# Layer 0 of a two-layer graph attention kernel centred on a quarter's maximum, with the later quarters of d made inside the first supertile

## The chip, the cores and the metric

The kernel runs on one core of a Trainium2 chip. The metric is the device time of one execution in microseconds (us), the median of the runs shown; lower is better. The engines are named as in the profile: PE (TensorE; PEld is its weight load), DVE (VectorE), ACT (ScalarE), POOL (GpSimd) and SP (SyncE). Each runs its own queue of instructions in order, and they wait for one another through semaphores.

## The reference

Two graph attention layers over 4096 nodes with 64 features and one 0/1 adjacency matrix of int32, each with a residual and a layer norm:

```python
def layer0(h, adj, a):                       # slope 0.01
    e = (h @ a[:64, 0])[:, None] + (h @ a[64:, 0])[None, :]
    e = jnp.where(e > 0, e, 0.01 * e)
    e = jnp.where(adj > 0, e, -9e15)
    return jax.nn.softmax(e, axis=1) @ h
...
x = _layernorm(x + layer0(x, adj, L0_gnn_a))
x = _layernorm(x + layer1(x, adj, L1_gnn_W, L1_gnn_a))   # on Wh = x @ W, slope 0.2, elu at the end
```

## The kernel before, in words

Write s = h·a1 for the rows and d = h·a2 for the columns of the matrix. The exponential of a leaky sum is one of two products: where s + d > 0 it is exp(s)·exp(d), elsewhere exp(slope·s)·exp(slope·d). So no 4096x4096 exponential is taken. ACT compares s + d with zero (`compare`, a Sign of four times 128x512), DVE turns the signs and the adjacency bits into two 0/1 masks (`negative` and `positive`, both bitwise on uint16), and PE multiplies each mask by the features weighted with exp(d - m) or exp(slope·(d - m)) (`products`, on `wmov`). The number m, the maximum of d, is taken off before the exponential so that it stays small; any m serves that keeps the differences within -40 and +20, which the kernel tests at its end.

The work goes in two layers of 8 supertiles (q, 512 rows each) of 8 steps (k, 512 columns each). Steps are counted here through the layers, so step 8 is k = 0 of the second supertile and step 9 its k = 1. In a step each engine has its part: ACT `compare` (L610), DVE `negative` (L749), `positive` (L760) and `extract` (L678: the bits of the next step's adjacency, which PE has transposed, from PSUM to SBUF), PE 32 matmuls, then `between()` in the middle of the step (transposes of the adjacency two steps ahead, L1084, and single pieces of other work), then 32 more. ACT has four buffers for its signs, DVE two for the positive masks.

Adjacency comes by POOL's DMA queue in four pieces for a supertile (`load_adj`); the very first piece comes in two halves (L448, L449). x comes in four quarters on ACT's queue (`x_landed[0..3]`).

The prologue makes s of the first supertile and d of all four quarters on DVE (`times` L848 and `sum_d` L856), takes the maximum of all 32 columns of d (`find_max`, L686), spreads it over the partitions through PE and back (`turn_stat`, `spread_max`, `spread_stat`, `take_max`), and centres d (`centre`, L697). PE also transposes W (L1177) and multiplies it by layer 1's a (L1180), into the bank `tb` that the adjacency transposes use afterwards; ACT copies the transposed W (L542), and DVE puts the product into `proj` (L876).

In the first supertile of layer 0 every step also makes the weights of one group of columns: POOL `multiply` (L297), DVE `weigh` (L735 and L738: what is left of float32 after two bf16 parts), ACT `keep_parts` (L566). PE's products of a step wait for the weights of that group; those of the later supertiles find them ready.

The queues are written out by hand: what stands in `body` of each engine is its order.

Of the kernel before, what the change touches and what calls it, by code (L numbers as in the profile page):

```python
# [5 lines left out]
P = 128  # L6
N = 4096
F = 64
NQ = 8
TI = 4  # L10
# [41 lines left out]
def fast_attention(nc, x, adj, a0, w1, a1, x1_dram, out, flag, stored):  # L52
# [7 lines left out]
    with ExitStack() as ctx:  # L60
# [55 lines left out]
        wt = xout[0:F, :, :].rearrange("p t d -> p (t d)")[:, 0:P]  # L116
# [161 lines left out]
        def multiply(eng, ops, layer, g):  # L278
# [3 lines left out]
            if layer == 1:  # L282

                eng.wait_ge(grp_set, 3 * (g + 1))
                eng.wait_ge(b_set, 4 if g < EARLY else 2 * (g - EARLY) + 6)
# [141 lines left out]
        def _(pool):  # L427
# [28 lines left out]
            for i in range(2):  # L456
                nc.gpsimd.tensor_copy(proj[i * F:(i + 1) * F, i, 0:F], wl1[i * F:(i + 1) * F, :]).then_inc(proj_low, 1)
                pool.wait_ge(proj_low, i + 1)

            pool.wait_ge(a_landed, 16)  # L460
            pool.wait_ge(x_landed[1], 16)
            nc.gpsimd.tensor_tensor(s_prod[:, TI:half], x_chunks[:, TI:half],
                                    att0[:, 0, :].unsqueeze(1).broadcast_to([P, half - TI, F]), ALU.mult)\
                .then_inc(s_next, 1)

            pool.wait_ge(val_set, 2)
            pool.wait_ge(ones_col, 1)
            pool.wait_ge(b_set, 2)
# [61 lines left out]
        def _(act):  # L530
# [4 lines left out]
            act.wait_ge(x_landed[0], 16)  # L535
            act.wait_ge(x_landed[1], 16)
            nc.scalar.copy(val[:, 0:half, 0:F], x_chunks[:, 0:half]).then_inc(val_set, 1)
            act.wait_ge(x_landed[2], 16)
            act.wait_ge(x_landed[3], 16)
            nc.scalar.copy(val[:, half:, 0:F], x_chunks[:, half:]).then_inc(val_set, 1)  # L540
            act.wait_ge(wt_turned, 1)
            nc.scalar.copy(wt[:, :], tb[0:F, 0, :]).then_inc(wt_copied, 1)  # L542
# [71 lines left out]
            def body(layer, q):  # L614
                done = before(layer, q)
                for k in range(KB):
                    if layer == 1 and is_first(q) and k == KB - 1:

                        exps_of_d(1, NB * (EARLY + 1), NB * KB, 3)
# [10 lines left out]
                    if layer == 0 and is_second(q) and k == KB - 1:  # L630
                        exps_of_s(0, 2, NQ)

                    if layer == 0 and is_last(q):
                        if k == 2:
                            exps_of_d(1, 0, NB * EARLY, 1)
                        if k >= 5:
                            keep_parts(1, k - 5)
                    if layer == 1 and is_first(q):
                        if k == 1:
                            exps_of_d(1, NB * EARLY, NB * (EARLY + 1), 2)  # L640
# [23 lines left out]
        def _(dve):  # L664
# [47 lines left out]
            def sum_s(q0, q1, sums):  # L712

                dve.wait_ge(s_next, 1)
# [97 lines left out]
            def find_limits(layer):  # L812

                dve.wait_ge(dcen_set, 4 if layer else 1)
# [43 lines left out]
            dve.wait_ge(x_landed[0], 16)  # L858
            times(0, piece, 1, d_prod).then_inc(d_mult, 1)
            times(0, TI, 0, s_prod).then_inc(s_first, 1)  # L860
            sum_d(0)
            dve.wait_ge(s_first, 1)
            nc.vector.tensor_reduce(scol[:, 0, 0, :], s_prod[:, 0:TI], AX.X, ALU.add).then_inc(s_set, 1)
            dve.wait_ge(s_set, 1)
            set_scur(0, 0, 0)
            for h in range(1, XP):
# [3 lines left out]
            dve.wait_ge(d_set, XP)  # L870
            find_max(0, KB * NB)

            dve.wait_ge(proj_zero, 1)
            dve.wait_ge(wa_ready, 1)
            for i in range(2):
# [690 lines left out]
```

## Time and profile before

| what | value |
|---|---|
| median of 3 runs | 456.08 us (455.73 to 457.12) |
| the profiled execution's own time | 455.49 us |
| its span on the core | 453.5 us |
| busy share of the span: PE, DVE, ACT, POOL | 91%, 84%, 85%, 54% |
| chain of work that ended last: PE's products | 59% |

The span is what the engines' records cover; the execution takes 2 us more around it. The chain of work that ended last is followed back from the last instruction to what released it, so its rows say which engine set the pace in a stretch.

### The profile page before, as it was taken

Reading aid. Unit: us, or ns where it says so; the run is one execution under the profiler, and the core shown is the slowest. Engines: PE = TensorE matmul, PEld = TensorE weight load, DVE = VectorE, ACT = ScalarE, POOL = GpSimd, SP = SyncE. Lnnn points to the kernel's source line nnn. Section 1 sums busy time; section 2 is a strip of 40 time slices with the busy share of each in tenths; the row PEclk is TensorE's granted clock in tenths of the full one; section 3 lists DMA queues with packets and bytes.
Section 4 is the critical chain, followed back from the end, with each engine's and each line's share of the span. In section 5 each row is a group of like instructions: output and inputs, shape, how many; then the busy total and the mean of one; then the engine's idle time right before and its main releaser. Section 6 shows DMA issues by size and latency. Waiting matters only on the chain.

```text
span 453.5 us, 11805 instructions
## 1 busy us (share of the span) xinstructions
PE 413.9 (91%) x4484; PEld 402.7 (89%) x4484; DVE 381.5 (84%) x691; ACT 384.2 (85%) x582; POOL 245.4 (54%) x289
## 2 busy tenths in 40 slices
PE   1699899999999999999978959999999999999980
PEld 1588899999999999999968958999999999999870
DVE  4799897888888798888899957989898988888974
ACT  4897997969799797988798579999999999999830
POOL 6433362755627374481853113749595959595930
PEclk9999999999999999999989988999999999999995
DMA  6999979898998979978000000000000000000000
GB/s 122 101 107 104 88 62 93 71 100 78 85 88 74 99 58 100 86 71 86 3 13 2 11 14 2 1 25 1 25 2 25 0 23 1 23 1 25 1 25 14
DMA packets 22476, 21.66 MB, mean 48 GB/s; under 512 B 1312, under 2 KB 22432, under 8 KB 22432
## 3 DMA queue, kind: packets, MB, share of 16 engines
q0 software_dynamic: 17424, 16.78, 42.5%
q1 hardware_dynamic: 3920, 3.25, 2.2%
q10 hardware_dynamic: 1088, 1.05, 0.7%
q8 instruction: 28, 0.46, 0.4%
q14 instruction: 16, 0.13, 0.1%
HBM read 69.30 MB, written 2.10 MB: 157 GB/s over the span
## 4 chain that ended last, share of the span: by engine, by line
PE 65%; DVE 20%; issue 7%; ACT 5%; POOL 1%; DMA 1%; DVEq 0%; POOLq 0%
PE acc L1154 59%; PE tb L1084 4%; DVE neg L749 4%; DVE pos L760 4%; ACT neg L610 4%; DVE mask_t L678 2%; DVE scr L775 1%; DVE split L735 1%; PE srcb L1094 1%; DMA mask_t<-in_x 1%; DVE odd L671 1%; DVE mask_t L735 1%; ACT wmov L566 1%; DVE mask_t L848 1%; PE pg L1128 1%
## 5 line engine op out<-in xcount | busy, mean ns | idle before, releaser
L1154 PE MATMUL acc<-wmov,pos 128*128 128x195 bf16 x2048 | 368.3, 250 | 15.1 <-DVE pos L760 12.1
L1154 PE MATMUL acc<-wmov,neg 128*128 128x195 bf16 x2048 | 368.3, 251 | 0.0
L610 ACT ACTIVATE neg<-srcb,dcol 128x512 int8<-128x512 f32 x512 | 357.2, 919 | 5.2 <-PE acc L1154 4.9
L1154 PEld LDWEIGHTS acc<-wmov,pos 128*128 128x128 fp8e4 x2048 | 203.3, 99 | 21.5 <-DVE pos L760 17.2
L1154 PEld LDWEIGHTS acc<-wmov,neg 128*128 128x128 fp8e4 x2048 | 202.4, 99 | 2.8 <-issue 1.3
L760 DVE TENSOR_TENSOR pos<-neg,mask_t 128x1024 uint16<-128x1024 uint16 x128 | 105.6, 825 | 18.8 <-PE acc L1154 6.9
L749 DVE TENSOR_TENSOR neg<-neg,mask_t 128x1024 uint16<-128x1024 uint16 x128 | 101.9, 796 | 13.9 <-ACT neg L610 10.1
L444 POOL DMA_DIRECT2D enc<-in_adj x31 | 24.8, 799 | 67.7 <-PE tb L1084 65.8
L678 DVE TENSOR_SCALAR mask_t<-tb 128x512 uint32<-128x512 uint32 (+1 forms) x64 | 43.8, 684 | 13.2 <-PE tb L1084 12.8
L1084 PE MATMUL tb<-ident,enc 128*128 128x128 f32 x256 | 40.3, 282 | 1.5 <-DMA enc<-in_adj 1.4
L671 DVE SCALAR_TENSOR_TENSOR odd<-mask_t,odd 128x1024 uint32<-128x1024 uint32 x32 | 40.5, 1264 | 0.0
L310 POOL TENSOR_TENSOR scr<-scr,acol 128x260 f32<-128x260 f32 x14 | 13.3, 951 | 39.7 <-DVE scr L775 39.7
L775 DVE TENSOR_REDUCE scr<-acc 128x130 f32<-128x390 f32 x60 | 29.8, 555 | 3.5 <-PE acc L1154 1.8
L1084 PEld LDWEIGHTS tb<-ident,enc 128*128 128x128 f32 x256 | 29.6, 145 | 2.2 <-DMA enc<-in_adj 2.0
L372 POOL TENSOR_TENSOR small<-small 128x4 f32<-128x4 f32 x14 | 20.9, 1495 | 1.2
L369 POOL TENSOR_SCALAR small<-mv 128x4 f32<-128x4 f32 x14 | 8.4, 601 | 22.6 <-DVE mv L793 22.4
L312 POOL TENSOR_TENSOR scr<-scr,acol 128x260 f32<-128x260 f32 x14 | 14.5, 1034 | 0.0
L331 POOL TENSOR_TENSOR scr<-scr 128x256 f32<-128x256 f32 x14 | 13.8, 986 | 1.1
L386 POOL TENSOR_TENSOR xout<-scr,small 128x256 f32<-128x256 f32 x14 | 13.7, 978 | 1.1
L315 POOL TENSOR_TENSOR scr<-scr 128x260 f32<-128x260 f32 x14 | 13.5, 965 | 1.1
L297 POOL TENSOR_TENSOR enc<-val,bcol 128x520 f32<-128x520 f32 x3 | 3.5, 1173 | 17.8 <-ACT bcol L549 11.9
L575 ACT COPY xt<-pg 128x256 f32<-128x256 f32 x6 | 2.2, 368 | 11.8 <-PE pg L1120 11.8
(134 smaller groups left out, 280.2 us busy)
## 6 DMA issues: line engine op xcount, KB each, us to landing
enc<-in_adj POOLq DMA_DIRECT2D x31, 512.0 KB, 8.4
mask_t<-in_x ACTq DMA_DIRECT2D x4, 256.0 KB, 5.1
x_rows<-xout SPq DMA_DIRECT2D x8, 128.0 KB, 3.8
resid<-x_rows SPq DMA_DIRECT2D x8, 128.0 KB, 2.1
out<-xout SPq DMA_DIRECT2D x8, 128.0 KB, 1.7
enc<-in_adj POOLq DMA_DIRECT2D x2, 256.0 KB, 7.9
resid<-in_a SPq DMA_DIRECT2D x1, 64.0 KB, 4.0
resid<-in_w SPq DMA_DIRECT2D x2, 16.0 KB, 4.0
```

The costliest lines, as they stand in the source:

```text
L312: ops.tensor_tensor(tmp, part[:, :, 1, :], wide(acol[:, layer, 1, q, :], FD), ALU.mult)\
L331: ops.tensor_tensor(numf, numf, tmpf, ALU.add).then_inc(done, 1)
L372: ops.tensor_tensor(rstd, var, mhalf, ALU.pow).then_inc(done, 1)
L444: nc.gpsimd.dma_start(enc8[:, u, :, :], adj_v[q, u]).then_inc(adj_landed[u], 16)
L610: ins = nc.scalar.activation(neg[:, k % SR, :, b], srcb[:, q % 2, :], ACT.Sign, bias=dcol[:, layer, c:c + 1])
L671: nc.vector.scalar_tensor_tensor(odd[:, :], mask_pairs[:, n, :], NOT_BINARY, odd[:, :], ALU.bitwise_and, ALU.bitwise_or).then_inc(looked, 1)
L678: nc.vector.tensor_scalar(mask_t[:, q, k, :, :], tb[:, :, :].bitcast(U32), WORD, None, ALU.bitwise_and).then_inc(masked, 1)
L749: nc.vector.tensor_tensor(neg16[:, k % SR, :], neg16[:, k % SR, :], bits, ALU.bitwise_and)\
L760: nc.vector.tensor_tensor(pos16[:, k % MR, :], neg16[:, k % SR, :], bits, ALU.bitwise_xor)\
L775: nc.vector.tensor_reduce(part[:, t, :, :], acc[t][:, 0:2 * WC].rearrange("p (s r c) -> p s c r", s=2, r=SPLIT), AX.X, ALU.add).then_inc(a ...
L1084: ins = nc.tensor.transpose(tb[:, t, :], enc[:, k // KP, t, k % KP * P:(k % KP + 1) * P], ident[:, :])
L1154: ins = nc.tensor.matmul(acc[t][:, side * WC:(side + 1) * WC], m[:, t * P:(t + 1) * P, b], wmov[:, c, side * WC:(side + 1) * WC], start=fi ...
```

## The change

1. `centre` takes off the maximum of the first quarter of d alone (`find_max(0, piece)`). The second quarter of d is still made in the prologue, but behind `find_max`; the third and fourth are made by DVE in steps 0 and 2 of the first supertile, with their `centre`, and their exponentials are taken by ACT in steps 2 and 4.
2. The first half piece of adjacency no longer waits for the first quarter of x.
3. ACT loads its function table ahead of x by a small copy, and copies x into `val` by quarters: two in the prologue, two behind the exponentials of step 0.
4. POOL makes the products for s of one supertile ahead of the weights, the rest behind them; its `multiply` of group 1 no longer waits for `positive` of step 0.
5. The transpose of W and its product with a move from the prologue into `between()` of steps 9 and 10, into the bank `pg`; the ACT copy between the two stands behind `compare` of step 9, and DVE's copies into `proj` in step 11.

```diff
@@ multiply
-            elif g:
-                eng.wait_ge(poss, max(g - 1, 1))
+            elif g > 1:
+                eng.wait_ge(poss, g - 1)
@@ gpsimd
-            pool.wait_ge(x_landed[0], 16)
             cut = P * NB
             nc.gpsimd.dma_start(enc8[:, 0, :, 0:cut], adj_v[0, 0][:, :, 0:cut]).then_inc(adj_first, 16)
+            pool.wait_ge(x_landed[0], 16)
             nc.gpsimd.dma_start(enc8[:, 0, :, cut:], adj_v[0, 0][:, :, cut:]).then_inc(adj_landed[0], 16)
             pool.wait_ge(x_landed[2], 16)
             for u in range(1, NU):
...
             pool.wait_ge(a_landed, 16)
+            products_for_s(TI, 2 * TI)
             pool.wait_ge(ones_col, 1)
             for g in range(KB):
+                if g % KP == 0:
+                    pool.wait_ge(val_set, g // KP + 1)
+                    pool.wait_ge(b_set, 2 * (g // KP) + 2)
                 multiply(pool, nc.gpsimd, 0, g)
                 if g % KP == 1:
                     load_adj(1, g // KP)
+            pool.wait_ge(x_landed[1], 16)
+            products_for_s(2 * TI, half)
@@ scalar, body
                         if k == 0:
-                            exps_of_d(0, 0, KB * NB, 0)
+                            for h in range(2):
+                                exps_of_d(0, h * piece, (h + 1) * piece, h)
+                            copy_x(2)
+                            copy_x(3)
                         else:
                             keep_parts(0, k - 1)
+                        if k in (2, 4):
+                            exps_of_d(0, (k // 2 + 1) * piece, (k // 2 + 2) * piece, k // 2 + 1)
...
+                    if layer == 0 and is_second(q) and k == 1:
+                        act.wait_ge(wt_turned, 1)
+                        nc.scalar.copy(wt, pg[0:F, 0:P]).then_inc(wt_copied, 1)
@@ vector, prologue
+            dve.wait_ge(d_set, 1)
+            find_max(0, piece)
+            make_d(1)
             spread_max(0)
             take_max(0)
-            centre(0, 0, KB * NB)
+            centre_piece(0)
+            centre_piece(1)
@@ vector, body
                     if layer == 0 and is_first(q):
+                        if k in (0, 2):
+                            make_d(k // 2 + 2)
+                            centre_piece(k // 2 + 2)
@@ tensor, between
+                        if layer == 0 and is_second(q):
+                            if k == 1:
+                                pe.wait_ge(mean_set, 1)
+                                pe.wait_ge(w_landed, 16 * 4)
+                                nc.tensor.transpose(pg[0:F, 0:P], wl1[:, :], ident[:, :]).then_inc(wt_turned, 1)
+                            if k == 2:
+                                pe.wait_ge(wt_copied, 1)
+                                nc.tensor.matmul(pg[:, P:P + 2], wt, att1[:, :], start=True, stop=True)\
+                                    .then_inc(wa_ready, 1)
```

`make_d(h)` is `times` and `sum_d` of quarter h, `centre_piece(h)` its `centre`.

Three places show the new order. The first is ACT's queue at the start of the second supertile: L610 (L618 in the changed kernel) are the comparisons, four rows to a step, and the first pair below is step 8. Before:

```order
L610 ACTIVATE neg<-srcb,dcol 128x512 [waits mm_done,spread]
L610 ACTIVATE neg<-srcb,dcol 128x512 x3
L610 ACTIVATE neg<-srcb,dcol 128x512 [waits mm_done]
L610 ACTIVATE neg<-srcb,dcol 128x512 x3
L610 ACTIVATE neg<-srcb,dcol 128x512 [waits mm_done]
```

The same place of the changed kernel:

```order
L618 ACTIVATE neg<-srcb,dcol 128x512 [waits mm_done,spread]
L618 ACTIVATE neg<-srcb,dcol 128x512 x3
L618 ACTIVATE neg<-srcb,dcol 128x512 [waits mm_done]
L618 ACTIVATE neg<-srcb,dcol 128x512 x3
L647 COPY xt<-pg 64x128 [waits wt_turned]
L618 ACTIVATE neg<-srcb,dcol 128x512 [waits mm_done]
```

The copy of the transposed W, with its wait for PE, now stands between the comparisons of steps 9 and 10.

The second place is DVE's queue around the first steps (neg and pos are the masks of a step, the copy from tb is `extract`, the two rows on split, mask_t and wmov are `weigh`). Before, steps 0 and 1:

```order
L749 TENSOR_TENSOR neg<-neg,mask_t 128x1024 [waits masked,signs]
L760 TENSOR_TENSOR pos<-neg,mask_t 128x1024 [waits negs]
L678 TENSOR_SCALAR mask_t<-tb 128x512 [waits turned]
L735 TENSOR_TENSOR mask_t<-mask_t 128x8x65 [waits w_prod1]
L738 TENSOR_TENSOR wmov<-mask_t 128x8x65 [waits w_vec]
L749 TENSOR_TENSOR neg<-neg,mask_t 128x1024 [waits masked,signs]
```

The same place of the changed kernel:

```order
L765 TENSOR_TENSOR neg<-neg,mask_t 128x1024 [waits masked,signs]
L776 TENSOR_TENSOR pos<-neg,mask_t 128x1024 [waits negs]
L694 TENSOR_SCALAR mask_t<-tb 128x512 [waits turned]
L751 TENSOR_TENSOR mask_t<-mask_t 128x8x65 [waits w_prod1]
L754 TENSOR_TENSOR wmov<-mask_t 128x8x65 [waits w_vec]
L864 TENSOR_TENSOR mask_t<-mask_t,resid 128x512 [waits x_landed2]
L872 TENSOR_REDUCE dcol<-mask_t 128x8 [waits d_mult]
L713 TENSOR_SCALAR dcen<-dcol,cmax 128x8 [waits cmax_set,d_set]
L765 TENSOR_TENSOR neg<-neg,mask_t 128x1024 [waits masked,signs]
```

Three instructions for the third quarter of d stand between the masks of step 0 and those of step 1, and three more between those of steps 2 and 3.

The third place is POOL's queue from the first adjacency DMA to the first `multiply`. Before:

```order
L448 DMA enc<-in_adj 128x4x512 [waits x_landed0,ones_set]
L449 DMA enc<-in_adj 128x4x512
L444 DMA enc<-in_adj 128x4x1024 [waits x_landed2]
L444 DMA enc<-in_adj 128x4x1024 x2
L457 COPY proj<-resid 64x64 [waits proj_zero,w_landed]
L457 COPY proj<-resid 64x64 [waits proj_low]
L462 TENSOR_TENSOR mask_t<-mask_t,resid 128x768 [waits x_landed1,a_landed,proj_low]
L297 TENSOR_TENSOR split<-val,bcol 128x8x65 [waits b_set,ones_col,val_set]
```

The same place of the changed kernel:

```order
L447 DMA enc<-in_adj 128x4x512 [waits ones_set]
L449 DMA enc<-in_adj 128x4x512 [waits x_landed0]
L444 DMA enc<-in_adj 128x4x1024 [waits x_landed2]
L444 DMA enc<-in_adj 128x4x1024 x2
L457 COPY proj<-resid 64x64 [waits proj_zero,w_landed]
L457 COPY proj<-resid 64x64 [waits proj_low]
L461 TENSOR_TENSOR mask_t<-mask_t,resid 128x256 [waits a_landed,proj_low]
L297 TENSOR_TENSOR split<-val,bcol 128x8x65 [waits b_set,val_set,ones_col]
```

The first half piece moved ahead of the wait for x; the rest of the loads still waits for the third quarter of x, and the weights of group 0 still stand behind all of it, with 256 instead of 768 elements of products for s between.

## Rows read from the trace of the kernel before

**Rows 1.** Page: costliest groups; the adjacency transposes, with TensorE's idle time before them.

```profile
L1084 PE MATMUL tb<-ident,enc 128*128 128x128 f32 x256 | 40.3, 282 | 1.5 <-DMA enc<-in_adj 1.4
```

**Rows 2.** Busy time of each engine from 58 to 85 us.

```profile
core 0: us, PE busy (x) PEld busy (x) DVE busy (x) ACT busy (x) POOL busy (x), PEclk, DMA share, GB/s
58.00:85.00 27.00, 26.79 (x297) 26.25 (x296) 23.32 (x46) 23.23 (x40) 12.55 (x16) 1.00 0.92 83
```

**Rows 3.** Chain of waits from 48 us: start, length in us, what.

```profile
48.81 0.70 DVE neg L749
...
50.30 0.60 DVE mask_t L678
...
57.49 1.04 DVE pos L760
...
58.58 1.56 PE acc L1154 x16
```

**Rows 4.** Timeline of the prologue: start, length, engine, line [idle before <- releaser].

```profile
6.11 1.00 POOL L448 DMA_DIRECT2D enc<-in_adj  x1 [3.62 <-DMA mask_t<-in_x]
...
7.86 2.21 POOL L444 DMA_DIRECT2D enc<-in_adj  x3
8.01 0.39 PE L1177 MATMUL tb<-ident,resid 128*64 128x128 f32 x1 [8.01 <-DMA att<-in_a]
...
8.19 1.06 PE L1094 MATMUL srcb<-ident,scur 128*128 128x128 f32 x4
...
8.95 0.68 DVE L848 TENSOR_TENSOR mask_t<-mask_t,resid 128x512 f32<-128x512 f32 x1
...
9.75 2.84 ACT L610 ACTIVATE neg<-srcb,dcol 128x512 int8<-128x512 f32 x4
...
10.27 0.68 DVE L848 TENSOR_TENSOR mask_t<-mask_t,resid 128x512 f32<-128x512 f32 x1
...
11.14 1.81 POOL L462 TENSOR_TENSOR mask_t<-mask_t,resid 128x768 f32<-128x768 f32 x1
...
13.50 0.24 DVE L697 TENSOR_SCALAR dcen<-dcol,cmax 128x32 f32<-128x32 f32 x1
13.78 0.23 ACT L548 ACTIVATE bcol<-dcen 128x32 f32<-128x32 f32 x1 [1.19 <-DVE dcen L697]
...
14.29 1.07 POOL L297 TENSOR_TENSOR split<-val,bcol 128x520 f32<-128x520 f32 x1 [1.34 <-ACT bcol L549]
```

**Rows 5.** Timeline of DVE in layer 0's first supertile.

```profile
15.39 0.70 DVE L735 TENSOR_TENSOR split<-split 128x520 f32<-128x520 f32 x1 [0.16 <-POOL split L297]
...
16.75 0.68 DVE L749 TENSOR_TENSOR neg<-neg,mask_t 128x1024 uint16<-128x1024 uint16 x1
...
21.64 0.68 DVE L749 TENSOR_TENSOR neg<-neg,mask_t 128x1024 uint16<-128x1024 uint16 x1
...
23.57 1.18 DVE L735 TENSOR_TENSOR split<-split 128x520 f32<-128x520 f32 x1
...
25.85 0.69 DVE L749 TENSOR_TENSOR neg<-neg,mask_t 128x1024 uint16<-128x1024 uint16 x1
...
29.78 0.69 DVE L749 TENSOR_TENSOR neg<-neg,mask_t 128x1024 uint16<-128x1024 uint16 x1
```

**Rows 6.** Timeline of ACT from 40 us (28 Signs in one row, four to a comparison).

```profile
45.91 19.25 ACT L610 ACTIVATE neg<-srcb,dcol 128x512 int8<-128x512 f32 x28
```

**Rows 7.** Timeline of PE: first product of step 9, and the transposes in its middle.

```profile
55.12 0.26 PE L1154 MATMUL acc<-wmov,pos 128*128 128x195 bf16 x1 [0.24 <-DVE pos L760]
...
56.52 0.60 PE L1084 MATMUL tb<-ident,enc 128*128 128x128 f32 x4
```

**Rows 8.** Busy times across a PE stall at the change of layers; granted clock is PEclk.

```profile
232.00:234.00 2.00, 0.36 (x5) 0.12 (x2) 1.89 (x3) 2.00 (x3) 1.01 (x1) 1.00 0.00 0
234.00:240.00 6.00, 5.34 (x42) 5.14 (x43) 5.86 (x9) 5.42 (x8) 1.13 (x2) 0.72 0.00 0
```

**Rows 9.** Page: DMA issues; queue, count, KB each, median us from issue to landing.

```profile
x_rows<-xout SPq DMA_DIRECT2D x8, 128.0 KB, 3.8
out<-xout SPq DMA_DIRECT2D x8, 128.0 KB, 1.7
```

More of the change, by code:

```diff
@@ L284, in multiply @@
                 eng.wait_ge(grp_set, 3 * (g + 1))
-                eng.wait_ge(b_set, 4 if g < EARLY else 2 * (g - EARLY) + 6)
+                eng.wait_ge(b_set, 2 * XP + (2 if g < EARLY else 2 * (g - EARLY) + 4))
                 eng.wait_ge(mm_done, KB * (NQ - 1) + g + 1)
                 eng.wait_ge(turned, KB * (NQ - 1) + 6 if g % 2 else 1)
-            elif g:
-                eng.wait_ge(poss, max(g - 1, 1))
+            elif g > 1:
+                eng.wait_ge(poss, g - 1)
             if n > 1:
@@ L458, in _, with products_for_s @@
                 pool.wait_ge(proj_low, i + 1)
+            def products_for_s(c0, c1):
+                nc.gpsimd.tensor_tensor(s_prod[:, c0:c1], x_chunks[:, c0:c1],
+                                        att0[:, 0, :].unsqueeze(1).broadcast_to([P, c1 - c0, F]), ALU.mult)\
+                    .then_inc(s_next, 1)
             pool.wait_ge(a_landed, 16)
[L461 to L466, printed above, removed]
+            products_for_s(TI, 2 * TI)
             pool.wait_ge(ones_col, 1)
-            pool.wait_ge(b_set, 2)
             for g in range(KB):
+                if g % KP == 0:
+                    pool.wait_ge(val_set, g // KP + 1)
+                    pool.wait_ge(b_set, 2 * (g // KP) + 2)
                 multiply(pool, nc.gpsimd, 0, g)
@@ L533, in _, with copy_x @@
                     .then_inc(x_landed[h], 16)
[L535 to L542, printed above, removed]
+            act.wait_ge(ones_set, 3)
+            nc.scalar.copy(ok[:, 0:1], ones[:, :])
+            def copy_x(h):
+                act.wait_ge(x_landed[h], 16)
+                cs = slice(h * piece, (h + 1) * piece)
+                nc.scalar.copy(val[:, cs, 0:F], x_chunks[:, cs]).then_inc(val_set, 1)
+            copy_x(0)
+            copy_x(1)
             def exps_of_d(layer, c0, c1, n):
@@ L712, in sum_s @@
             def sum_s(q0, q1, sums):
-                dve.wait_ge(s_next, 1)
+                dve.wait_ge(s_next, 1 if q1 == 2 else 2)
                 dve.wait_ge(s_first, 2 if q1 == NQ else 1)
@@ L812, in find_limits @@
             def find_limits(layer):
-                dve.wait_ge(dcen_set, 4 if layer else 1)
+                dve.wait_ge(dcen_set, XP + 3 if layer else XP)
                 for i, op in enumerate((ALU.min, ALU.max)):
@@ L856, in sum_d, with make_d @@
                 nc.vector.tensor_reduce(dcol[:, 0, cs], d_prod[:, cs], AX.X, ALU.add).then_inc(d_set, 1)
[L858 to L866, printed above, removed]
+            def make_d(h):
                 dve.wait_ge(x_landed[h], 16)
@@ L869, in _, with centre_piece @@
                 sum_d(h)
[L870 to L875, printed above, removed]
-                nc.vector.tensor_copy(proj[i * F:(i + 1) * F, i, F:PD], tb[i * F:(i + 1) * F, 1, 0:2])\
-                    .then_inc(proj_set, 1)
+            def centre_piece(h):
+                dve.wait_ge(d_set, h + 1)
+                centre(0, h * piece, (h + 1) * piece)
+            dve.wait_ge(x_landed[0], 16)
+            times(0, TI, 0, s_prod).then_inc(s_first, 1)
+            times(0, piece, 1, d_prod).then_inc(d_mult, 1)
+            dve.wait_ge(s_first, 1)
+            nc.vector.tensor_reduce(scol[:, 0, 0, :], s_prod[:, 0:TI], AX.X, ALU.add).then_inc(s_set, 1)
+            sum_d(0)
+            dve.wait_ge(s_set, 1)
+            set_scur(0, 0, 0)
+            dve.wait_ge(d_set, 1)
+            find_max(0, piece)
+            make_d(1)
             spread_max(0)
             take_max(0)
-            centre(0, 0, KB * NB)
+            centre_piece(0)
+            centre_piece(1)
             extract(0, 0)
@@ L969, in body @@
                         if k == 2:
-                            dve.wait_ge(val_set, 2)
+                            dve.wait_ge(val_set, XP)
                             find_limits(0)
@@ L973, in body @@
                             sum_s(2, 4, 3)
+                        if k == 3:
+                            dve.wait_ge(proj_zero, 1)
+                            dve.wait_ge(wa_ready, 1)
+                            for i in range(2):
+                                nc.vector.tensor_copy(proj[i * F:(i + 1) * F, i, F:PD], pg[i * F:(i + 1) * F, P:P + 2])\
+                                    .then_inc(proj_set, 1)
                         if k == 4:
@@ L1174, in _ @@
             pe.wait_ge(ident_set, 1)
-            pe.wait_ge(w_landed, 16 * 4)
-            nc.tensor.transpose(tb[0:F, 0, :], wl1[:, :], ident[:, :]).then_inc(wt_turned, 1)
             spread_rows(0, 0)
-            pe.wait_ge(wt_copied, 1)
-            nc.tensor.matmul(tb[:, 1, 0:2], wt[:, :], att1[:, :], start=True, stop=True).then_inc(wa_ready, 1)
             turn_stat(0)
             spread_stat(0)
-            pe.wait_ge(proj_set, 2)
-            pe.wait_ge(proj_low, 2)
             turn_masks(0, 0)
```

11 lines of the change are left out of this document (7 added, 4 removed).

## The prediction

> **What bounds the kernel now.** I read the page first, then the busy times by stretch, the chain of waits, and the timelines of single engines at the places that the change touches. From 58 us on PE sets the pace of layer 0: it is busy 26.79 of 27.00 us [rows 2], and over the whole run its adjacency transposes sat idle for only 1.4 us because of a DMA [rows 1]. So a microsecond by which PE starts late at 58 us is not won back in this layer. What comes before is different. The chain of waits runs through DVE up to `positive` of step 10 (57.49 us) and enters PE's products at 58.58 [rows 3]: the prologue and the first supertile are DVE's. The masks of steps 0, 1, 2 and 3 start at 16.75, 21.64, 25.85 and 29.78 us [rows 5], and DVE does something nearly all that time. The question is therefore when the products of step 10 can start, and what happens to PE there.
>
> **Term 1, start of the masks of step 0 (now 16.75 us).** Two queues have to be ready for POOL's first `multiply`, which starts at 14.29 [rows 4].
> ACT's side gets earlier. Now its comparison of step 0 runs from 9.75 and the exponentials from 13.78, since centring (13.50) comes late: d of all quarters is made first, 1.32 us a quarter (8.95 to 10.27) [rows 4]. In the changed kernel `find_max` stands behind the first quarter alone, so centring is done under ACT's comparison. The transposes of s on PE need not stand behind that of W, whose wait ended at 8.01, and take 1.06 us [rows 4]; the comparison then starts at about 9.05 and, at 2.84 us, ends at 11.9. The exponentials move from 13.78 to 11.9, and `multiply` could start at 12.4.
> The masks follow 16.75 - 14.29 = 2.46 us behind it. Since `multiply` of group 1 now comes directly behind that of group 0, it runs while DVE does the first L735. Such a row beside a `multiply` takes 1.18 us instead of 0.70 [rows 5], so the masks would start at 12.4 + 2.46 + 0.48 = 15.3, which is 1.4 us earlier.
> POOL's side can spoil this. Its queue waits for the third quarter of x, then issues three DMAs (7.86, 2.21 us), makes two small copies (until 11.14) and the products for s, 1.81 us for 768 elements [rows 4], so an estimated 0.6 for 256. With x as punctual as now POOL is free at 7.86 + 2.21 + 1.07 + 0.6 = 11.7, in time. But the first adjacency half was issued at 6.11 after 3.62 us of idleness [rows 4], so it can go at 2.5, and its stream then meets x, which now is loaded ahead of it. The trace shows no adjacency beside x. The nearest rows are stores of 128 KB: 3.8 us to land in layer 0, beside the adjacency stream, and 1.7 in layer 1, without it [rows 9]. A quarter of x is 256 KB, so its delay lies between 0 and 2 x 2.1 = 4.2 us. I take the middle, 2.1, because part of x is through before the adjacency begins. POOL is then free at 13.8, 1.4 us behind what ACT allows, and the masks start at 15.3 + 1.4 = 16.7. **Term 1: 0, bounds -1.4 and +2.1.**
> The Trainium skill (DMA: Bandwidth & Descriptors, Issuing engines are not separate DMA queues) says that transfers started from different engines run on the same 16 DMA engines and interleave. That speaks against loading the piece at once, and by it the delay is above zero; the two store rows agree, and the size is theirs.
>
> **Term 2, DVE's work in the first supertile.** Two quarters of d move from the prologue, where most of their time was on the way anyway, into steps 0 and 2, where DVE has no free time: 2 x (1.32 + 0.24 for centring [rows 4]) = 3.1 us. On the other side step 0 is now 21.64 - 16.75 = 4.89 us long, against 3.93 from step 2 to 3 [rows 5]: the difference lies around the weights of group 1, which POOL makes only behind `positive` of step 0. I let the removed wait give back all of it, 0.96. POOL's second part of products for s falls beside DVE's work of steps 6 and 7, for which I add 0.1. **Term 2: +2.2, bounds 1.8 and 2.6** (with or without one more 0.48 stretch). ACT's four exponentials in steps 2 and 4 and its copies of x in step 0 (about 1 us) find it early: the comparison of step 1 would have to be later than 20 us to hold DVE. The comparison of step 8 stands behind the last `keep_parts`, which waits for DVE's last `weigh`, so this delay passes on in full.
>
> **Term 3, the copy of W on ACT.** ACT's 28 Signs from 45.91, four to a comparison, take 19.25 us together, 2.75 a step [rows 6]: step 9 is compared by 51.4, step 10 by 54.2. PE starts the products of step 9 at 55.12 and reaches its middle at 56.52 [rows 7]. So ACT is 5.1 us ahead of that middle, and needs to be ahead, because between comparison and products lie two DVE passes. In the changed kernel ACT, after step 9, waits for the transpose of W that PE makes in that very middle, behind the adjacency transposes (0.60). Queued behind ACT's wait is the comparison of step 10; DVE's masks of step 10 wait for it, and PE's products for these. Counted in the times of before: adjacency transposes issued by 57.0; transpose of W 0.3 (0.39 in the prologue [rows 4]; four of them take 0.60 here); copy 0.17 (an estimate: 128 columns, at 0.69 for a comparison's 512); comparison 2.75 to 60.2; masks 50.30 - 48.81 = 1.49 [rows 3] to 61.7, and with the semaphores 61.8. Step 10 started at 58.58 [rows 3]. PE's second half of step 9 covers the first part; the rest is an idle PE. **Term 3: +3.2, bounds 2.9 and 3.9** (upper: both masks at 1.04, as the one at 57.49 [rows 3], beside POOL). It happens once: afterwards ACT needs 2.75 a step against PE's 27.0 / 8 = 3.4 and gets ahead again.
>
> **Term 4, the clock.** At the change of layers PE stood idle 1.64 of 2 us (232 to 234), and over the following 6 us the granted clock was 0.72: part of it at 1.2 instead of 2.4 GHz, which costs 6 x 0.28 = 1.7 us of PE's work [rows 8]. The idle time before step 10 is longer, over 3 us, and PE is the bound behind it. **Term 4: +1.4, bounds 0 and 1.7**; a little less than 1.7, as the low stretch may begin while PE still waits.
> The Trainium skill (TensorE: Matmul & The Clock Gate, Part 1: The HAM clock gate) names 1.2 GHz as the state that idleness brings back. The rows at the change of layers agree; by the page alone the sum would hold this term too, and rival B none.
>
> **The rest.** The product of W and a in step 10 is two small matmuls on a bound PE: 0.1. DVE's two copies into `proj` fall in step 11, when PE is behind and DVE waits anyway; without that cover they cost a few tenths. The table load and the copies of x in ACT's prologue lie under the loads. The first adjacency piece is needed at about 10.4; if it came later it would only meet the wait for the weights.
>
> **Sum.** 0 + 2.2 + 3.2 + 1.4 + 0.1 = 6.9 us. The profiled execution's own time of 455.49 gives 462.4; it stands 0.6 under the median of 456.08, which gives 463.0.
>
> **Rivals.**
> A, ACT's wait costs nothing, being work on an engine that runs ahead. For it: ACT is 5 us ahead and idle at other times. Against it: the comparison of the next step is queued behind the wait, and the lead is what covers comparison and masks. Terms 3 and 4 fall away: 456.08 + 2.3 = 458.4, and 457.0 if term 1 comes out at its best. Chance 0.07.
> B, the stall is there, but the clock does not fall: 461.6. For it: the change of layers also has short stalls. Chance 0.15.
> C, x is held up by its full bound: term 1 is +2.1, 465.1. For it: the skill's page on DMA. Chance 0.10.
> D, x is not held up, and term 1 is -1.4: 461.6. Chance 0.13.
> E, faster: layer 0 is paced by the adjacency stream, not by PE. The stall would then be absorbed while the stream runs on, and what counts is that it starts 3.6 us earlier (2.5 instead of 6.1 [rows 4]): 452.5. It decides if PE's waits for adjacency in this layer exceed the stall; the trace has 1.4 us of them [rows 1] against over 3. Chance 0.03.
> That leaves 0.50 for the forecast itself.
>
> **How the numbers follow.** The time is the forecast's, 463.0. The range from 459.8 to 465.6 holds the forecast, B and D and most of C, with the bounds of terms 1 and 4 taken singly; A and E are outside it. About 0.3%, or 1.4 us, is what a measurement of this kernel can tell from no change. Faster than that is E alone, 0.03; within it lies the better part of A, 0.04; slower is all else, 0.93.
>
> **What would show it.** ACT idle for about 6 us in the second supertile, before the copy of W, with PE as its releaser. PE idle for over 3 us before the products of step 10, with the chain there running PE, ACT, DVE, PE, and the granted clock under 1 right behind it. Masks of step 0 at about 16.7 and of step 3 about 2 us later than 29.78, with POOL, not ACT, as what the first `multiply` waited on. From 70 us to the end the same stages, shifted. I would be wrong if ACT's comparison of step 10 stood before the copy in time, if DVE's pace in the first supertile took up the quarters of d without a shift, or if something behind 70 us gave the delay back.

## The result and the profile after

The changed kernel takes 462.64 us (median of 4 runs, 462.18 to 463.53), the kernel before 455.9 on the same chip: ratio 1.0153, 95% interval 1.0134 to 1.0171, so 6.7 us slower. The forecast was 463.0. The profiled execution of the changed kernel takes 463.04 us, its span 461.1.

First the page of the changed kernel, its rows of the `negative` masks and of the adjacency transposes.

```profile
L765 DVE TENSOR_TENSOR neg<-neg,mask_t 128x1024 uint16<-128x1024 uint16 x128 | 102.5, 801 | 17.6 <-ACT neg L618 14.0
...
L1114 PE MATMUL tb<-ident,enc 128*128 128x128 f32 x256 | 40.3, 281 | 2.6 <-DMA enc<-in_adj 2.6
```

DVE waited 14.0 us for ACT's comparisons. The transposes waited 2.6 us for adjacency instead of 1.4 [rows 1], 1.23 of it for the first piece (below).

Busy time by stretch, the columns those of [rows 2]:

```profile
58.00:85.00 27.00, 23.71 (x244) 22.93 (x242) 18.07 (x39) 22.86 (x40) 8.76 (x12) 0.94 0.71 64
...
60.00:62.00 2.00, 0.22 (x3) 0.00 (x0) 0.04 (x1) 2.00 (x4) 0.03 (x1) 1.00 0.56 27
62.00:64.00 2.00, 0.49 (x6) 0.49 (x7) 1.90 (x4) 2.00 (x4) 0.00 (x0) 1.00 1.12 104
64.00:66.00 2.00, 2.00 (x15) 1.90 (x13) 1.68 (x7) 2.00 (x4) 1.68 (x2) 0.51 1.11 105
66.00:68.00 2.00, 2.00 (x15) 1.64 (x14) 1.74 (x6) 2.00 (x4) 0.00 (x0) 0.64 0.28 26
```

PE was busy all of the first stretch before [rows 2] and misses 3.3 us of it now, between 60 and 64 us. Behind that gap the granted clock is 0.51 and 0.64: 15 matmuls run in 2 us, where the same stretch of e3 below has 22 at full clock. By the granted clock that is at most 2 x 0.49 + 2 x 0.36 = 1.7 us of PE's work. The window from 62 to 64 us still has 1.00, so the clock fell behind PE's new start at 63.51, not while PE waited.

The chain of waits at that place, start, length and what:

```profile
50.42 0.70 DVE neg L765
...
56.73 1.56 PE acc L1184 x16
58.29 0.44 PE tb L1114 x4
58.73 0.12 PE pg L1229
...
58.87 0.26 ACT xt L647
59.13 2.75 ACT neg L618 x4
...
61.97 0.70 DVE neg L765
...
62.76 0.70 DVE pos L776
...
63.51 2.36 PE acc L1184 x16
...
71.10 2.77 PE acc L1184 x32
```

The masks of step 8 start at 50.42, where [rows 3] have 48.81. The chain then runs PE, ACT, DVE, PE: the transpose of W in the middle of step 9 (L1229), ACT's copy, the comparison of step 10, both masks, and the products of step 10 at 63.51 instead of 58.58, 4.93 us late. These 16 products are the first half of the step (the page has 4096 for 128 steps, so a step has two halves of 16, not of 32 as the words on the kernel have it). They take 2.36 us, most of it at the low clock; the 16 at 56.73 took 1.56. The second half of step 11 follows at 71.10, 6.88 us behind the 64.22 of before.

The timeline of all engines, in order of time:

```profile
8.32 2.21 POOL L444 DMA_DIRECT2D enc<-in_adj  x3 [1.76 <-DMA mask_t<-in_x]
...
11.25 1.11 PE L1114 MATMUL tb<-ident,enc 128*128 128x128 f32 x4 [1.23 <-DMA enc<-in_adj]
...
12.06 1.07 POOL L297 TENSOR_TENSOR split<-val,bcol 128x520 f32<-128x520 f32 x1 [0.16 <-ACT bcol L556]
12.40 0.69 DVE L694 TENSOR_SCALAR mask_t<-tb 128x512 uint32<-128x512 uint32 x1 [1.71 <-PE tb L1114]
13.09 1.07 POOL L297 TENSOR_TENSOR mask_t<-val,bcol 128x520 f32<-128x520 f32 x1
13.16 1.55 DVE L751 TENSOR_TENSOR split<-split 128x520 f32<-128x520 f32 x1
...
15.36 0.69 DVE L765 TENSOR_TENSOR neg<-neg,mask_t 128x1024 uint16<-128x1024 uint16 x1
...
19.28 0.68 DVE L864 TENSOR_TENSOR mask_t<-mask_t,resid 128x512 f32<-128x512 f32 x1
...
20.86 0.68 DVE L765 TENSOR_TENSOR neg<-neg,mask_t 128x1024 uint16<-128x1024 uint16 x1
...
25.07 0.69 DVE L765 TENSOR_TENSOR neg<-neg,mask_t 128x1024 uint16<-128x1024 uint16 x1
...
30.71 0.68 DVE L765 TENSOR_TENSOR neg<-neg,mask_t 128x1024 uint16<-128x1024 uint16 x1
...
43.42 1.87 DVE L776 TENSOR_TENSOR pos<-neg,mask_t 128x1024 uint16<-128x1024 uint16 x1
43.45 1.28 POOL L461 TENSOR_TENSOR mask_t<-mask_t,resid 128x512 f32<-128x512 f32 x1
...
58.87 0.26 ACT L647 COPY xt<-pg 64x128 f32<-64x128 f32 x1 [5.78 <-PE pg L1229]
```

The masks of steps 0 to 3 start at 15.36, 20.86, 25.07 and 30.71, against 16.75, 21.64, 25.85 and 29.78 [rows 5]: the first supertile begins 1.39 us earlier and has lost that by step 3. POOL issues its three loads at 8.32 instead of 7.86 [rows 4], so the wait for the third quarter of x held them only 0.46 us longer, and the first `multiply` waited for ACT, not for POOL's own queue. In step 6 one `positive` takes 1.87 us beside POOL's second lot of products for s. ACT, which went through [rows 6] without a wait, stands idle for 5.78 us in front of the copy of W.

The masks of the last steps are 6.88 us late too (439.46 against 432.58), and so is DVE's last row (455.06 against 448.18): between 71 us and there nothing adds to it or gives it back. The spans differ by 7.6; the other 0.7 lies behind the last store, issued at 455.52 and 448.63.

### The profile page after: what moved, and what is told of

It reads as the page before. It is cut to its first block, busy times and chain, and to the rows that moved or that the text cites. A ratio compares the mean times of both kernels' runs of the same rounds, so it can differ in the third digit from the quotient of the medians.

```text
span 461.1 us, 11823 instructions
## 1 busy us (share of the span) xinstructions
PE 413.6 (90%) x4484; PEld 400.7 (87%) x4484; DVE 383.6 (83%) x694; ACT 385.5 (84%) x591; POOL 246.1 (53%) x290
## 4 chain that ended last, share of the span: by engine, by line
PE 64%; DVE 19%; ACT 7%; issue 6%; DMA 1%; POOL 1%; DVEq 0%; POOLq 0%
PE acc L1184 57%; ACT neg L618 6%; PE tb L1114 5%; DVE neg L765 4%; DVE pos L776 4%; DVE mask_t L694 1%; DVE scr L791 1%; PE srcb L1124 1%; DVE split L751 1%; DMA mask_t<-in_x 1%; DVE odd L687 1%; DVE mask_t L751 1%; ACT wmov L574 1%; DVE enc L751 1%; PE pg L1158 1%
## 5 line engine op out<-in xcount | busy, mean ns | idle before, releaser
L618 ACT ACTIVATE neg<-srcb,dcol 128x512 int8<-128x512 f32 x512 | 357.3, 912 | 6.5 <-PE acc L1184 4.2
L694 DVE TENSOR_SCALAR mask_t<-tb 128x512 uint32<-128x512 uint32 (+1 forms) x64 | 43.8, 685 | 14.9 <-PE tb L1114 14.8
L372 POOL TENSOR_TENSOR small<-small 128x4 f32<-128x4 f32 x14 | 19.9, 1421 | 1.2
L1124 PE MATMUL srcb<-ident,scur 128*128 128x128 f32 x64 | 10.1, 282 | 7.8 <-DVE scur L741 7.8
L386 POOL TENSOR_TENSOR xout<-scr,small 128x256 f32<-128x256 f32 x14 | 14.8, 1058 | 1.1
L1124 PEld LDWEIGHTS srcb<-ident,scur 128*128 128x128 f32 x64 | 7.3, 141 | 8.0 <-issue 7.7
L339 POOL TENSOR_TENSOR scr<-scr,small 128x256 f32<-128x256 f32 x14 | 10.6, 758 | 6.7 <-DVE small L799 5.7
```

The lines of the kernel that those rows point to most:

```text
L372: ops.tensor_tensor(rstd, var, mhalf, ALU.pow).then_inc(done, 1)
L386: ops.tensor_tensor(xout[:, :, :], numf, wide(rstd, F), ALU.mult).then_inc(done, 1)
L618: ins = nc.scalar.activation(neg[:, k % SR, :, b], srcb[:, q % 2, :], ACT.Sign, bias=dcol[:, layer, c:c + 1])
L694: nc.vector.tensor_scalar(mask_t[:, q, k, :, :], tb[:, :, :].bitcast(U32), WORD, None, ALU.bitwise_and).then_inc(masked, 1)
L1124: ins = nc.tensor.transpose(srcb[:, bank, t * P:(t + 1) * P], scur[:, t:t + 1].broadcast_to([P, P]), ident[:, :])
```

## The experiments

**Without ACT's wait (e1).** DVE, which runs behind the transpose anyway, copies the transposed W.

```diff
@@ scalar, body, step 9
-                        act.wait_ge(wt_turned, 1)
-                        nc.scalar.copy(wt, pg[0:F, 0:P]).then_inc(wt_copied, 1)
@@ vector, body, step 10
                         if k == 2:
+                            dve.wait_ge(wt_turned, 1)
+                            nc.vector.tensor_copy(wt, pg[0:F, 0:P]).then_inc(wt_copied, 1)
                             dve.wait_ge(val_set, XP)
```

> The changed kernel, but DVE instead of ACT copies the transposed W, behind the masks of step 10. Theory (ACT's wait stalls PE for 3.3 us and the clock falls for 1.7): both go, about 5 us less than the changed kernel, 457.6 us; no wait of ACT for the transpose of W, no low clock in the second supertile. Rival (the time is lost in the first supertile, ACT's wait is only where it shows): about 462, with PE waiting for something else there.

Measured: 457.95 us, ratio to before 1.0048 (1.0028 to 1.0068). The window over the place of the stall:

```profile
56.00:64.00 8.00, 7.75 (x84) 7.12 (x82) 7.65 (x15) 8.00 (x13) 6.27 (x9) 1.00 0.69 60
```

PE works through, at full clock. The stall and the clock together are worth 462.64 - 457.95 = 4.7 us; terms 3 and 4 had 4.6. What is left against before is 2.5: the masks of step 8 start 2.10 late (50.91 against 48.81; 0.49 of it is new against the changed kernel, as the first quarter of x came 0.47 later in this execution), and PE now makes the transpose and the product of W where it has no free time (0.4, below).

**The move of W alone (e2).** The kernel before, with only part 5 of the change, as in its diff.

> The kernel before with one part of the change: the transpose of W, its copy on ACT and its product stand in steps 9 to 11. Theory: the stall is made by this part alone, 3.3 us, and 1.7 of low clock behind it, 455.9 + 5.0 = 461 us, less up to 0.3 that the prologue no longer spends on W. Rival (the stall needs the longer first supertile): within 1 us of the kernel before.

Measured: 461.47 us, ratio 1.0125 (1.0079 to 1.0172). ACT's timeline:

```profile
56.56 0.26 ACT L632 COPY xt<-pg 64x128 f32<-64x128 f32 x1 [5.77 <-PE pg L1202]
```

The window behind it:

```profile
62.00:64.00 2.00, 2.00 (x15) 1.88 (x13) 1.69 (x3) 2.00 (x4) 1.59 (x2) 0.50 1.08 102
```

The same wait, 5.77 us, in a kernel whose first supertile is no longer than before: its masks of step 8 start at 48.11, 0.70 ahead of before. The products of step 10 start at 61.19, 2.61 behind, so the stall is 3.3 us here too, and the low clock follows. From step 8 to the last masks this execution loses 5.3 us, as the changed kernel does (6.88 - 1.61). By the medians part 5 alone makes 6.0 of the 6.7 us, but the interval, 3.6 to 7.8, is wide.

**PE kept busy in the stall (e3).** In front of the products of step 10 PE gets 32 matmuls that wait for nothing. They go into columns of the bank `acc[0]` that no product uses. This kernel does not return the reference's result; that they disturb the sums of that bank is the likely reason, not shown. Only its time is read here.

```diff
+                    if layer == 0 and is_second(q) and k == 2:
+                        for i in range(32):
+                            nc.tensor.matmul(acc[0][:, 2 * WC:512], wmov[:, i, 0:P], wmov[:, i, 0:512 - 2 * WC], start=True, stop=True, skip_group_check=True)
                     products(layer, q, k, between)
```

> The changed kernel with 32 extra matmuls of 122 columns ahead of the products of step 10, where PE stands idle; their results land in columns that nothing reads. Theory (3.3 us of stall and 1.7 us of low clock are separate terms): the stall stays, the clock stays at 1.00, 461 us, 1.7 less than the changed kernel. Rival (the low clock has another cause, or costs nothing): 462.6 us or, if the extra work doesn't fit into the idle time, more.

Measured: 460.95 us, ratio 1.0105 (1.0063 to 1.0147). The window behind the stall, then the chain from step 10 to the middle of step 11:

```profile
64.00:66.00 2.00, 2.00 (x22) 1.82 (x20) 1.67 (x7) 2.00 (x4) 1.67 (x2) 1.00 1.12 105
```

```profile
63.53 1.56 PE acc L1184 x16
...
65.52 0.31 PE pg L1233 x2
...
69.58 2.42 PE acc L1184 x28
```

The products of step 10 start as late as in the changed kernel, 63.53, and take 1.56 us again instead of 2.36. From there to the second half of step 11 it is 6.05 us, against 7.59 in the changed kernel (63.51 to 71.10) and 5.64 before (58.58 to 64.22). So the low clock costs 7.59 - 6.05 = 1.54, and the product of W with a, L1233, costs 6.05 - 5.64 = 0.41 with what it does to its neighbours. The medians agree: 462.64 - 460.95 = 1.7.

**The second lot of products for s later (e4).** POOL makes it when the first supertile is through.

```diff
             pool.wait_ge(x_landed[1], 16)
+            pool.wait_ge(poss, KB)
             products_for_s(2 * TI, half)
```

> The changed kernel, but POOL makes its second lot of products for s only behind the masks of step 7, when DVE waits for ACT. Theory (that lot, beside DVE's masks of step 6, stretched one of them from 0.69 to 1.87 us): step 6 is 1.2 us shorter and the kernel too, 461.4 us. Rival (the DMA that POOL issues there stretches the mask, not the products): less than 0.4 us gained.

Measured: 461.42 us, ratio 1.0119 (1.0071 to 1.0167). DVE's timeline:

```profile
43.50 0.69 DVE L777 TENSOR_TENSOR pos<-neg,mask_t 128x1024 uint16<-128x1024 uint16 x1
...
49.32 0.69 DVE L766 TENSOR_TENSOR neg<-neg,mask_t 128x1024 uint16<-128x1024 uint16 x1 [1.18 <-ACT neg L619]
```

`positive` of step 6 takes 0.69 instead of 1.87, and the masks of step 8 start 1.10 earlier (49.32 against 50.42). The medians differ by 1.2, though the runs of the two overlap (460.33 to 462.80 here); at the last masks the profiled executions are 1.06 apart.

**The removed wait alone (e5).** The kernel before, with `multiply` of group 1 freed as in part 4.

```diff
-            elif g:
-                eng.wait_ge(poss, max(g - 1, 1))
+            elif g > 1:
+                eng.wait_ge(poss, g - 1)
```

> The kernel before without the wait of POOL's multiply of group 1 for the masks of step 0, nothing else. Theory (term 2's gain is real, but the product now lies beside DVE's first weigh row and stretches it): step 0 is 0.97 us shorter and its masks start 0.5 to 0.85 us later, 0.1 to 0.5 us gained together, not told from no change in the total. Rival (the removed wait is a gain of 1 us): 454.5 us.

Measured: 455.82 us, ratio 1.0008 (0.9998 to 1.0017), no difference that can be told. DVE's timeline:

```profile
15.37 1.55 DVE L735 TENSOR_TENSOR split<-split 128x520 f32<-128x520 f32 x1
...
17.57 0.69 DVE L749 TENSOR_TENSOR neg<-neg,mask_t 128x1024 uint16<-128x1024 uint16 x1
...
21.34 0.69 DVE L749 TENSOR_TENSOR neg<-neg,mask_t 128x1024 uint16<-128x1024 uint16 x1
```

Step 0 is 3.77 us long instead of 4.89, but its masks start 0.82 later, since the first L735 now lies beside the second `multiply` (1.55 us). What step 0 gains by the removed wait is mostly paid in front of it: 0.3 is left at step 1.

**The first adjacency half waits for x again (e6).** Part 2 undone, the rest as changed.

```diff
-            nc.gpsimd.dma_start(enc8[:, 0, :, 0:cut], adj_v[0, 0][:, :, 0:cut]).then_inc(adj_first, 16)
             pool.wait_ge(x_landed[0], 16)
+            cut = P * NB
+            nc.gpsimd.dma_start(enc8[:, 0, :, 0:cut], adj_v[0, 0][:, :, 0:cut]).then_inc(adj_first, 16)
```

> The changed kernel, but the first half piece of adjacency waits for the first quarter of x again. Theory (the piece landed at about 11.2 us in the changed kernel and was nearly the last thing that step 0 waited for): its transposes start at about 13.5 instead of 11.25, and the masks of step 0 at 16.7 to 17.2 instead of 15.36; 464.2 us. Rival (the piece is hidden behind the weights of group 0, and its early start only disturbs x): 462.6 us or a little less.

Measured: 463.12 us, ratio 1.0176 (1.016 to 1.0192), 0.5 above the changed kernel, with runs that overlap, and not the 1.6 that I expected. The timeline, then the chain at steps 10 and 11, then the window in which PE starts again:

```profile
7.81 2.20 POOL L444 DMA_DIRECT2D enc<-in_adj  x3
...
13.28 1.11 PE L1114 MATMUL tb<-ident,enc 128*128 128x128 f32 x4 [3.10 <-DMA enc<-in_adj]
...
16.38 0.69 DVE L765 TENSOR_TENSOR neg<-neg,mask_t 128x1024 uint16<-128x1024 uint16 x1
```

```profile
65.06 1.56 PE acc L1184 x16
...
71.12 0.95 PE acc L1184 x11
```

```profile
64.00:66.00 2.00, 0.94 (x11) 0.94 (x12) 1.83 (x7) 2.00 (x5) 0.22 (x1) 1.00 1.12 100
```

POOL issues its three loads at 7.81 instead of 8.32, so in this pair the early piece had held them up by 0.5. Without it the first transposes come 2.03 us later and the masks of step 0 1.02, less than the 1.3 to 1.8 that I expected: the first row of `weigh` starts 1.88 later but no longer lies beside a `multiply` and takes 0.69 instead of 1.55. Step 0 itself is 0.50 longer (6.00 us), and the products of step 10 come 1.55 later (65.06). But in this execution the clock did not fall behind a stall of the same length, so that the second half of step 11 starts where it does in the changed kernel (71.12 and 71.10). The delay is real and the clock hid it. That the clock differs from run to run also among the other runs of e6, which lie between 462.64 and 464.24, is likely, but not shown.

**The third quarter of d in the prologue (v1).** e1 and e4 together (their edits are above), and DVE makes the third quarter of d while it waits for the first adjacency bits (1.71 us of idleness before L694 above).

```diff
@@ vector, prologue
             centre_piece(1)
+            make_d(2)
+            centre_piece(2)
             extract(0, 0)
@@ vector, body
-                        if k in (0, 2):
+                        if k == 2:
                             make_d(k // 2 + 2)
```

> The changed kernel with the copy of W on DVE, POOL's second lot of products for s behind the masks of step 7, and the third quarter of d made and centred in the prologue, where DVE waits for the first adjacency transposes. Theory: 4.7 us from the stall and clock, 1.2 from the products, 1.5 from the quarter, 455.2 us, no different from the kernel before. Rival (the gap in the prologue is not free, as the extract of step 0 gets later): 456 us or more.

Measured: 455.27 us, ratio 0.9996 (0.9987 to 1.0004). DVE's timeline:

```profile
15.35 0.68 DVE L762 TENSOR_TENSOR neg<-neg,mask_t 128x1024 uint16<-128x1024 uint16 x1
...
19.26 0.69 DVE L762 TENSOR_TENSOR neg<-neg,mask_t 128x1024 uint16<-128x1024 uint16 x1
```

The masks of step 0 start where they did in the changed kernel (15.36), so the quarter is free there, and step 0 is 3.91 us long instead of 5.50. The profiled execution is 1.14 us ahead of before at step 8, 0.7 from step 12 on (the W work on PE takes the rest) and 0.1 behind from 282 us on. The chain at that place, before and then v1:

```profile
272.48 8.71 PE acc L1154 x80
```

```profile
271.78 9.53 PE acc L1185 x80
```

The same 80 products take 0.82 us longer, and that is the lead. The granted clock from 272 to 278 us, in windows of 2 us, was 0.75, 0.50 and 0.90 before and 0.50, 0.50 and 0.75 in v1, so more of a low stretch lies on these products. Why it does is open.

**The weights first (v2).** v1, with ACT's exponentials in front of its first comparison (they stood behind it), POOL's copies and products behind the first weights, and DVE's `weigh` in front of `extract` (POOL's part of the edit is left out below).

```diff
@@ scalar, body
+                    if layer == 0 and is_first(q) and k == 0:
+                        for h in range(2):
+                            exps_of_d(0, h * piece, (h + 1) * piece, h)
                     compare(layer, q, k)
@@ vector, prologue
-            extract(0, 0)
             weigh(0, 0)
+            extract(0, 0)
```

> The one above, and the weights of group 0 sooner: ACT's exponentials ahead of its comparison of step 0, POOL's two copies and its first lot of products for s behind the weights of group 1, DVE's weigh ahead of the extract of step 0. Theory: the masks of step 0 start 0.7 us earlier, 454.5 us. Rival (the comparison of step 0, now behind the exponentials, or the adjacency holds the masks): as the one above, 455.2 us.

Measured: 456.69 us, ratio 1.0023 (1.0009 to 1.0036): 1.4 us worse than v1, where I expected better. DVE's timeline:

```profile
15.61 0.69 DVE L763 TENSOR_TENSOR neg<-neg,mask_t 128x1024 uint16<-128x1024 uint16 x1
...
18.89 1.56 DVE L763 TENSOR_TENSOR neg<-neg,mask_t 128x1024 uint16<-128x1024 uint16 x1
...
25.04 0.69 DVE L763 TENSOR_TENSOR neg<-neg,mask_t 128x1024 uint16<-128x1024 uint16 x1
```

The weights came earlier, but both rows of `weigh` now lie beside POOL's work and take 1.55 and 1.11 us, so step 0 starts at 15.61 instead of 15.35. Step 0 is then shorter (3.28 us instead of 3.91), but step 1 takes 6.15 us instead of v1's 4.21, with one mask row of 1.56 and 1.10 us of waiting for PE's transposes of adjacency, and step 2 6.62 instead of 5.65, with a row of `weigh` of 2.13 beside a `multiply`. The profiled execution was the slowest of the eight.

**W in the prologue's gap (v3).** v1, with the transpose of W and its product back in the prologue, but behind the work for the maximum, where PE waits for adjacency; DVE copies the transposed W there (PE's part of the edit is shown).

```diff
@@ tensor, prologue
             spread_stat(0)
+            pe.wait_ge(cmax_set, 1)
+            pe.wait_ge(w_landed, 16 * 4)
+            nc.tensor.transpose(pg[0:F, 2 * P:3 * P], wl1[:, :], ident[:, :]).then_inc(wt_turned, 1)
             turn_masks(0, 0)
+            pe.wait_ge(wt_copied, 1)
+            nc.tensor.matmul(pg[:, 3 * P:3 * P + 2], wt, att1[:, :], start=True, stop=True).then_inc(wa_ready, 1)
             turn_masks(0, 1)
```

> This is v1 (no ACT wait, late products for s, third quarter of d in the prologue) with the transpose of W and its product with a brought back into the prologue, where PE waits for the first adjacency piece anyway; DVE copies the transposed W behind the centring of the second quarter, ACT copies the product behind the copies of x in step 0. My theory (the prologue has free time in this place, and PE has none in steps 9 and 10): masks of step 0 as in v1 (15.35), products of steps 9 to 11 some 0.4 us earlier than in v1, about 454.9 us, ratio 0.998 to 0.9995. Rival (the gap is not free: the copy by DVE or the additional work on PE holds up the first extract and with it the masks): 455.3 or more, masks of step 0 behind 15.5.

Measured: 454.7 us, ratio to before 0.9976 (0.9965 to 0.9988), the one version that is faster than before, by 0.24%, with an interval that leaves 1 out. The timeline, then the chain:

```profile
10.24 0.42 PE L1209 MATMUL pg<-ident,resid 128*64 128x128 f32 x1 [0.25 <-DVE cmax L721]
...
15.44 0.69 DVE L767 TENSOR_TENSOR neg<-neg,mask_t 128x1024 uint16<-128x1024 uint16 x1
```

```profile
48.03 0.70 DVE neg L767
...
57.80 1.56 PE acc L1183 x16
```

The time came out at 454.7 where I expected 454.9, but not by my mechanism. PE was spared about 0.4 us in steps 9 and 10, yet the masks of step 8 start at 48.03, 0.36 later than in v1 (47.67), so the masks of step 12 are only 0.04 us ahead of v1's. The products of step 10 start at 57.80, 0.78 before those of [rows 3], and this execution keeps that lead to the last masks, where the one of v1 lost it: its granted clock was 1.00 from 272 to 278 us. How much of the 0.6 between the medians of v1 and v3 is the clock's was not measured.

## Why the prediction was right, point by point

**The bound** held. PE paces layer 0 from 58 us on, the first supertile is DVE's, and what is late at step 11 stays late.

**Term 1** (0, measured -1.39) failed at one step: "I take the middle, 2.1, because part of x is through before the adjacency begins". The loads that wait for the third quarter of x are issued 0.46 us later, not 2.1 (at 7.76 to 8.32 in the seven traces with the early piece, at 7.80 to 7.86 in the four without), so POOL was free in time and ACT released `multiply`, against the prediction's own sign. On ACT's side `multiply` starts at 12.06 (12.4 forecast) and the masks at 15.36 (15.3). That the second number fits is luck: the first row of `weigh` takes 1.55 beside `multiply` of group 1, 0.37 more than the 1.18 taken from [rows 5], and that uses up the 0.34 by which `multiply` was early. This was rival D's mechanism. The Trainium skill (DMA: Bandwidth & Descriptors, Issuing engines are not separate DMA queues) has transfers of different engines interleave; a delay above zero agrees with it, and the two store rows [rows 9] gave a size more than four times too large for this one.
The first adjacency piece "would only meet the wait for the weights", as the prediction has it: that held, with little to spare. DVE waits for the piece (1.71 us before L694), but its first row of `weigh` starts at 13.16, right behind the end of `multiply` (12.06 + 1.07 = 13.13), and in v1 that `extract` starts 0.66 later (13.06) without moving the masks. With a piece 2.03 us later, in e6, 1.02 of it reaches step 0.

**Term 2** (+2.2, measured +3.0: the masks of step 8 are 1.61 late, after a start 1.39 early) was too small, and above its upper bound of 2.6 (which adds up to 2.7: 2.2 + 0.48). By steps: step 0 takes 5.50 us instead of 4.89 (+0.61), step 2 5.64 instead of 3.93 (+1.71), step 4 4.25 instead of 4.76 (-0.51), step 6 4.53 instead of 3.34 (+1.19). The two quarters of d cost 1.58 each (19.28 to 20.86, 29.06 to 30.64), 3.2 for the 3.1 of the sum; the other 0.13 of step 2 is a longer row of `weigh` beside a `multiply` (1.33 instead of 1.20). The removed wait gave back 0.97, as forecast; but e5 shows that 0.82 of such a gain is paid in front of step 0, where the 1.55 above stands. The step that failed is "POOL's second part of products for s falls beside DVE's work of steps 6 and 7, for which I add 0.1": it cost 1.19, and e4 gave 1.2 back. Step 4's -0.51 is the same effect the other way round: a float32 row that lay beside a `multiply` for 1.84 us before takes 1.33 now.
Terms 1 and 2 together came to 1.61 instead of 2.2 because their errors have opposite signs, which is luck. The masks of step 3, forecast about 2 us later than 29.78, were 0.93 later.

**Term 3** (+3.2) measured 4.93 - 1.61 = 3.32, and its mechanism is the one that the runs show. ACT's 5.1 us of lead turned into a wait of 5.78 for a transpose in the middle of the step that it had already compared, and the comparison of step 10 was queued behind it. e1 removed the wait and with it the stall; e2 made the stall, 3.31 us, in the kernel before. Rival A is refuted by both.

**Term 4 and the rest** (+1.5) measured 6.88 - 4.93 = 1.95 in the profiled execution, of which e3 puts 1.54 down to the clock (1.4 forecast; the reason for taking less than 1.7, a low stretch that begins while PE still waits, did not happen) and 0.41 to the product of W with a, where the sum had "two small matmuls on a bound PE: 0.1": two matmuls take 0.31 there, and the products behind them 1.49 instead of 1.39. Rival B is refuted for this execution, as for those of e2 and e4, and, by e3's median, for the usual one; but e6 has one execution in which it held, so a single stall of this length can cost either bound.

**Sum.** 1.61 + 3.32 + 1.95 = 6.88, and the difference of the medians is 6.7. That 6.88 meets the 6.9 of the sum so closely is luck: the first two terms together were 0.6 too large, the last two 0.1 and 0.45 too small. What was right without luck is the stall, its length and the low clock behind it. Rival C's bound is far from the 0.46 measured, and rival E found nothing for it: PE did not catch up anywhere. The chances of the rivals add up to 0.48, so 0.52 was left for the forecast, not 0.50.

## What to carry to other kernels

Before a small instruction is put on an engine that runs ahead, look at what is queued behind it: the lead of that engine is in use by whoever needs its next result, and a wait on a late producer spends all of it at once. Work that leaves the prologue is not free because the engine that gets it looks idle on average; put it into a wait that the trace shows (here DVE's and PE's before the first adjacency bits), since v1 and v3, which also hold e1 and e4, turned the same change from a loss into nothing and then into a small gain. And a two-input pass on DVE must be priced with whatever POOL runs beside it.

## What the runs showed of the hardware

**A pass of DVE with two inputs waits out POOL's pass.** The rows of the changed kernel above read alike: POOL's `multiply` ends at 13.09 + 1.07 = 14.16 and DVE's L751 beside it at 14.71; POOL's products end at 44.73 and `positive` at 45.29. In both DVE ends 0.55 to 0.56 us behind POOL, a little less than the 0.69 that it takes alone. So in these rows the price is not a slow-down in proportion but nearly the rest of POOL's instruction. The Trainium skill (SBUF — State Buffer, Who interferes with whom) says that such an instruction and one of GpSimd that reads SBUF contend for a shared read interface, and that the one issued first holds it for its whole instruction while the other blocks. The lengths agree, and beside `multiply` the order does too; in step 6 `positive` starts 0.03 us ahead of POOL (43.42 against 43.45) and is still the one that waits, so the order of such close starts in the profile does not tell which. By that rule the 0.1 of term 2 would have been about 1.2, an estimate from POOL's 1.81 us for 768 elements [rows 4].

**One stall, two outcomes.** PE stood still for 3.3 us before step 10 in the changed kernel and in e6. The granted clock behind it was 0.51 and then 0.64 in one, a mixture of 1.2 and 2.4 GHz, and 1.00, which is 2.4 GHz, in the other; 16 products took 2.36 and 1.56 us. From step 10 to the second half of step 11 it took 7.59 us in the changed kernel, 7.67 in e2 and 7.64 in e4, but 6.06 in e6 and 6.05 in e3, whose stall was filled. So three of the four profiled executions with the bare stall paid for the clock. What decides was not tried.
